# Fetching the rows of expert rounds by token number, in place of a scatter of all tokens and a read-back

### What is the reference?

```python
h = layernorm(h + attention_block(h))            # 576 tokens x 256
logits = h @ Wr + br
idx = argmax(logits, -1)                         # one of 8 experts
gate = softmax(logits)[idx]
for e in range(8):
    y = gelu(h @ W1[e] + b1[e]) @ W2[e] + b2[e]  # 256 -> 1024 -> 256
    out += y * (gate * (idx == e))[:, None]
h = layernorm(h + out)
```

### Which lines change?

The tokens' rows are stored plainly, in token order, by two direct transfers as soon as the payload is complete; row 0 of that tensor is blank. For each round a 0/1 matrix (bfloat16, 576 tokens x 128 slots, made by one VectorE instruction, `ask`) is multiplied on TensorE with the token numbers in two parts (`number`, ten matmuls of one column), which gives for each slot the number of its token, or 0. VectorE turns this into integers (`told`), and GpSimd fetches the 128 rows of the round with one indirect DMA (`fetch`). Rounds 4 to 7 are fetched only if they run. The matrix gather on TensorE is left for round 0 alone; round 1 is now turned from fetched rows like the others. The scatter, the clearing of the 1024 rows and the read-back go, and so does SyncE's wait for the scatter ahead of the spare weights.

```diff
@@ -59,6 +59,8 @@
 RF = FIXED // GP
 RD = -(-SPARE // GP)
 NR = RF + RD
+FIRST = 0
+ASKED = [r for r in range(1, RF)] + [FIRST] + [r for r in range(RF, NR)]
 BW = F + D
 FAR = 4096.0
 EXP_W = KT * F + FT * D
...
@@ -372,10 +379,8 @@
             sp.wait_ge(bias_clear, 1)
             for q in range(3):
                 sp.dma_start(bias[q * SL:q * SL + E, :], eb_d).then_inc(bias_in, 16)
-            sp.wait_ge(zero_ready, 1)
-            sp.dma_start(xs_dram.rearrange("(c p) d -> p c d", p=P),
-                         zero.rearrange("p (o d) -> p o d", o=1).broadcast_to((P, NR, ROW_W)))\
-                .then_inc(rows_cleared, 16)
+            sp.wait_ge(blank_ready, 1)
+            sp.dma_start(tok_dram[0:1, :], blank[:, :]).then_inc(rows_out, 16)
 
             for i, (t0, n) in enumerate(TILES):
                 sp.wait_ge(vt_ready, i + 1)
...
@@ -400,11 +405,12 @@
             for e in range(E - 1, E):
                 sp.dma_start(we[:, e * EXP_W:(e + 1) * EXP_W], we_d[e]).then_inc(we_in[e], 16)
 
+            whole = TOK // P
+            sp.wait_ge(pay_ready, 2)
+            sp.dma_start(tok_dram[1:1 + whole * P, :].rearrange("(i p) c -> p i c", p=P), pay[:, 0:whole, :])\
+                .then_inc(rows_out, 16)
+            sp.dma_start(tok_dram[1 + whole * P:, :], pay[0:TOK - whole * P, whole, :]).then_inc(rows_out, 16)
             n_rounds = rounds_in_use(sp)
-            sp.wait_ge(xs_out, 16 * NT)
-            rows_of = xs_dram.rearrange("(r p) d -> p r d", p=P)
-            sp.dma_start(xr[:, 0:RF, :], rows_of[:, 0:RF, :]).then_inc(xr_in[0], 16)
-            sp.dma_start(xr[:, RF:NR, :], rows_of[:, RF:NR, :]).then_inc(xr_in[1], 16)
 
             def owner(k):
                 return sp.value_load(metai[0:1, k:k + 1], min_val=0, max_val=E - 1)
...
@@ -707,19 +713,30 @@
             last.then_inc(rank_mm, 1)
 
 
-            def gather(r):
+            def number(q):
+                pe.wait_ge(permb_ready, q + 1)
+                dst = bank[5 if q == 0 else 7][:, 2 * P + q:2 * P + q + 1]
+                for i, (t0, n) in enumerate(TILES):
+                    for c in range(2):
+                        last = pe.matmul(dst, permb[0:n, q % 2, i, :], tokb[0:n, i, c:c + 1],
+                                         start=(i == c == 0), stop=(i == NT - 1 and c == 1))
+                last.then_inc(tid_mm, 1)
+
+            def gather():
                 for k in range(KT):
                     for i, (t0, n) in enumerate(TILES):
                         if k == 0 and i in (0, 2):
-                            pe.wait_ge(perm_ready, 2 * r + (1 if i == 0 else 2))
+                            pe.wait_ge(perm_ready, 1 if i == 0 else 2)
                         last = pe.matmul(bank[6 + k][:, 0:P], pay[0:n, i, k * P:(k + 1) * P],
-                                         perm[0:n, i, r * P:(r + 1) * P], start=(i == 0), stop=(i == NT - 1))
+                                         perm[0:n, i, :], start=(i == 0), stop=(i == NT - 1))
                     last.then_inc(gather_mm, 1)
+                    if k == 0:
+                        number(0)
 
             def turn(r):
-                pe.wait_ge(xr_in[r // RF], 16)
-                if r > 2:
-                    pe.wait_ge(turn_ready, r - 2)
+                pe.wait_ge(xr_in[r], 16)
+                if r > 1:
+                    pe.wait_ge(turn_ready, r - 1)
                 for k in range(KT):
                     last = pe.transpose(bank[6][:, k * P:(k + 1) * P], xr[:, r, k * P:(k + 1) * P], ident)
                 last.then_inc(turn_mm, 1)
...
@@ -764,27 +781,34 @@
                 last.then_inc(round_mm, 1)
 
             pe.wait_ge(shift_ready, 1)
-            gather(0)
+            gather()
             pe.wait_ge(mine_ready, 1)
             pe.wait_ge(bias_split, 3)
             up_bias(0)
             pe.wait_ge(gather_ready, KT)
             up(0)
-            gather(1)
+            number(1)
+            number(2)
+            turn(1)
             up_bias(1)
-            pe.wait_ge(gather_ready, 2 * KT)
+            pe.wait_ge(turn_ready, 1)
             up(1)
+            number(3)
+            number(4)
             n_rounds = rounds_in_use(pe)
             turn(2)
             down(0)
             up_bias(2)
-            pe.wait_ge(turn_ready, 1)
+            pe.wait_ge(turn_ready, 2)
             up(2)
+            number(5)
+            number(6)
             turn(3)
             down(1)
             up_bias(3)
-            pe.wait_ge(turn_ready, 2)
+            pe.wait_ge(turn_ready, 3)
             up(3)
+            number(7)
             for r in range(RF, NR):
                 with pe.If(n_rounds > r):
                     turn(r)
...
@@ -998,14 +1021,28 @@
             link(v.tensor_tensor(seat[:, :], row[:, :], seat[:, :], ALU.add))
             link(v.tensor_tensor(row[:, :], seat[:, :], over[:, :], ALU.add))
 
-            def place_rows(r, lo, hi):
-                v.tensor_tensor(perm[:, lo:hi, r * P:(r + 1) * P],
+            def place_rows(lo, hi):
+                v.tensor_tensor(perm[:, lo:hi, :],
                                 row[:, lo:hi].rearrange("p (i o) -> p i o", o=1).broadcast_to((P, hi - lo, P)),
-                                cst("slotno")[:, r * P:(r + 1) * P].rearrange("p (o n) -> p o n", o=1)
-                                .broadcast_to((P, hi - lo, P)), ALU.is_equal).then_inc(perm_ready, 1)
-
-            place_rows(0, 0, 2)
-            place_rows(0, 2, NT)
+                                cst("slotno").rearrange("p (o n) -> p o n", o=1).broadcast_to((P, hi - lo, P)),
+                                ALU.is_equal).then_inc(perm_ready, 1)
+
+            def ask(q, where):
+                if q >= 2:
+                    v.wait_ge(tid_mm, q - 1)
+                v.scalar_tensor_tensor(out=permb[:, q % 2, :, :],
+                                       in0=where[:, :].rearrange("p (i o) -> p i o", o=1).broadcast_to((P, NT, P)),
+                                       scalar=float(-P * ASKED[q]),
+                                       in1=cst("slotno").rearrange("p (o n) -> p o n", o=1).broadcast_to((P, NT, P)),
+                                       op0=ALU.add, op1=ALU.is_equal).then_inc(permb_ready, 1)
+
+            def told(lo, hi):
+                v.wait_ge(tid_mm, hi)
+                v.tensor_copy(tidi[:, lo:hi], bank[5 if lo == 0 else 7][:, 2 * P + lo:2 * P + hi]).then_inc(tid_ready, 1)
+
+            place_rows(0, 2)
+            place_rows(2, NT)
+            ask(0, row)
 
             tb = tmp[:, :].rearrange("p (e j) -> p e j", e=E)
             counts = bank[4][:, NT * E:(NT + 1) * E].rearrange("p (e o) -> p e o", o=1)
...
@@ -1023,16 +1060,8 @@
             link(v.tensor_reduce(away[:, :], first[:, :, :], AX, ALU.add))
             link(v.scalar_tensor_tensor(out=away[:, :], in0=over[:, :], scalar=1.0 / FAR, in1=away[:, :],
                                         op0=ALU.mult, op1=ALU.mult))
-            v.tensor_tensor(rowi[:, :], seat[:, :], away[:, :], ALU.add).then_inc(row_ready, 1)
-
-            def keep_gathered(r):
-                for k in range(KT):
-                    v.wait_ge(gather_mm, r * KT + k + 1)
-                    v.tensor_copy(xeT[:, r, k, :], bank[6 + k][:, 0:P]).then_inc(gather_ready, 1)
-
-            keep_gathered(0)
-            place_rows(1, 0, 2)
-            place_rows(1, 2, NT)
+            link(v.tensor_tensor(pos[:, :], seat[:, :], away[:, :], ALU.add))
+            told(0, 1)
             link(v.tensor_tensor(cnt[:, 2, :], cnt[:, 3, :], cnt[:, 1, :], ALU.add))
             tc = tmp[:, :].rearrange("p (c e) -> p c e", e=E)
             mark(v.tensor_tensor(tc, cnt[:, 2, :].rearrange("p (o e) -> p o e", o=1).broadcast_to((P, GP * RD, E)),
...
@@ -1043,11 +1072,15 @@
             v.tensor_scalar(metai[:, 0:GP * RD], meta[:, :], float(E - 1), None, ALU.min).then_inc(meta_ready, 1)
             v.tensor_scalar(metai[:, GP * RD:GP * RD + 1], more[:, RD:RD + 1], float(RF), None, ALU.add)\
                 .then_inc(meta_ready, 1)
+            for k in range(KT):
+                v.wait_ge(gather_mm, k + 1)
+                v.tensor_copy(xeT[:, 0, k, :], bank[6 + k][:, 0:P]).then_inc(gather_ready, 1)
             v.tensor_scalar(mine[:, RF * P:NR * P].rearrange("p (s n) -> p s n", n=SL),
                             meta[:, :].rearrange("p (s o) -> p s o", o=1).broadcast_to((P, GP * RD, SL)),
                             cst("part"), None, ALU.is_equal).then_inc(slot_ready, 1)
+            ask(1, pos)
+            ask(2, pos)
             n_rounds = rounds_in_use(v)
-            keep_gathered(1)
 
             def turn_hidden(r):
                 for s in range(GP):
...
@@ -1081,11 +1114,20 @@
                 v.tensor_scalar(eout[o], z, st[:, 6:7], st[:, 9:10], ALU.subtract, ALU.mult).then_inc(eout_ready, 1)
 
             turn_hidden(0)
+            told(1, 3)
+            ask(3, pos)
+            ask(4, pos)
             turn_hidden(1)
+            told(3, 5)
```

(79 more changed lines are left out.)

### What does the profiler show before the change?

The page is one execution under the profiler, slowest core; times in us unless marked ns, Lnnn a source line. Parts: engine busy times, 40 slices in busy tenths (PEclk is TensorE's granted clock), DMA queues, the critical chain, the costliest instruction groups (busy, mean ns, idle before and its releaser), DMA issues.

```text
span 207.0 us, 4202 instructions
## 1 busy us (share of the span) xinstructions
PE 170.0 (82%) x1620; PEld 117.1 (57%) x1620; DVE 106.9 (52%) x345; ACT 55.7 (27%) x137; POOL 68.7 (33%) x94
## 2 busy tenths in 40 slices
PE   2999949856887798569999999499999999976630
PEld 2677525445766687356778877486655555542210
DVE  0038494985557759691001688554527438445050
ACT  2013313355343332455540002602113123110000
POOL 3020576893199998870000000036001011010101
PEclk9999988998899999996999999769999999999696
DMA  6999912509993002999969100002699999999100
GB/s 191 319 417 414 291 38 62 141 15 200 278 418 135 0 0 57 402 434 424 437 275 336 73 2 0 0 29 85 217 413 407 424 416 419 418 416 398 50 6 14
DMA packets 11471, 46.95 MB, mean 227 GB/s; under 512 B 1405, under 2 KB 6527, under 8 KB 8120
## 3 DMA queue, kind: packets, MB, share of 16 engines
q1 hardware_dynamic: 10936, 45.45, 58.1%
q0 software_dynamic: 512, 1.19, 1.6%
HBM read 43.80 MB, written 3.03 MB: 226 GB/s over the span
## 4 chain that ended last, share of the span: by engine, by line
PE 50%; POOL 15%; DVE 14%; DMA 14%; issue 4%; SPq 1%; ACT 0%; POOLq 0%; DVEq 0%
PE bank L762 9%; PE bank L677 8%; PE bank L744 8%; DMA expert_w<-we_in 7%; PE bank L666 7%; DMA expert_w<-v_scratch 5%; PE bank L477 4%; POOL expert_w L1279 4%; PE bank L715 4%; POOL expert_w L1269 3%; PE bank L506 3%; DVE expert_w L837 2%; POOL biasb L1281 2%; DVE scr L867 2%; POOL mid L1286 2%
## 5 line engine op out<-in xcount | busy, mean ns | idle before, releaser
L762 PE MATMUL bank<-expert_w,scr 128*32 128x256 f32 x384 | 24.9, 397 | 3.8 <-DMA expert_w<-we_in 3.8
L1305 POOL DMA_INDIRECT out<-res,eti x6 | 5.9, 987 | 53.9 <-DVE res L1081 53.9
L744 PE MATMUL bank<-expert_w,scr 128*32 128x256 f32 x384 | 22.2, 380 | 1.7 <-DMA expert_w<-we_in 1.7
L1298 POOL DMA_INDIRECT chunk_rows<-pay,rowi x5 | 5.4, 1090 | 46.8 <-DVE rowi L1026 45.5
L762 PEld LDWEIGHTS bank<-expert_w,scr 128*32 128x32 f32 x384 | 12.6, 115 | 14.2 <-DMA expert_w<-we_in 5.2
L1201 ACT ACTIVATE scr<-bank 128x256 f32<-128x256 f32 x24 | 9.2, 383 | 40.4 <-PE bank L744 40.4
L477 PE MATMUL bank<-expert_w 128*128 128x256 f32 (+1 forms) x60 | 16.4, 431 | 3.9 <-DMA expert_w<-tokw_in 3.9
L666 PE MATMUL bank<-nT,expert_w 128*128 128x256 f32 (+1 forms) x64 | 17.9, 436 | 0.0
L677 PE MATMUL bank<-w,scr 128*128 128x256 f32 (+1 forms) x80 | 17.6, 380 | 0.0
L744 PEld LDWEIGHTS bank<-expert_w,scr 128*32 128x32 f32 x384 | 11.5, 110 | 10.3 <-DMA expert_w<-we_in 2.7
L677 PEld LDWEIGHTS bank<-w,scr 128*128 128x128 f32 (+1 forms) x80 | 14.3, 180 | 3.2 <-issue 0.3
(11 more groups left out here) (150 smaller groups left out, 282.3 us busy)
## 6 DMA issues: line engine op xcount, KB each, us to landing
expert_w<-we_in SPq DMA_DIRECT2D x8, 2048.0 KB, 16.2
expert_w<-we_in SPq DMA_DIRECT2D x16, 1024.0 KB, 12.6
expert_w<-xT_in SPq DMA_DIRECT2D x6, 288.0 KB, 4.2
expert_w<-v_scratch SPq DMA_DIRECT2D x3, 360.0 KB
chunk_rows<-pay SPq DMA_DIRECT2D x1, 1032.0 KB, 15.0
scr<-chunk_rows SPq DMA_DIRECT2D x2, 516.0 KB, 4.2
expert_w<-w_in SPq DMA_DIRECT2D x1, 1024.0 KB, 10.9
w<-w_in SPq DMA_DIRECT2D x1, 1024.0 KB, 12.3
```

What stands on the lines that cost most here:

```text
L744: last = pe.matmul(bank[s][g * SL:(g + 1) * SL, 0:FG], xeT[:, r % 2, k, s * SL:(s + 1) * SL], w1_of(e, g, k), start=False, stop=(k == KT - 1))
L762: last = pe.matmul(y[s * SL:(s + 1) * SL, 0:D], ehT[:, r % 2, s, j * SL:(j + 1) * SL], w2_of(place(r, s), j), start=False, stop=(j == FT - 1))
```

### What were the times without the change?

| | before |
|---|---|
| median of 3 runs | 208.84 us (206.96 to 209.12) |
| profiled execution, own time | 209.01 us |
| span in the profile | 207.0 us |
| PE busy | 170.0 us (82%) |
| DVE busy | 106.9 us (52%) |
| POOL busy | 68.7 us (33%) |
| DMA moved | 46.95 MB, 227 GB/s mean |
| mean granted TensorE clock | 0.942 |

### What happened to the run time?

Change in run time: +2.9%.

The changed kernel takes 214.66 us (median of four executions, 213.99 to 215.0) against 208.98 us before: a ratio of 1.0289, 95% interval 1.0219 to 1.0359. It is slower, and outside the predicted range. The profiled execution took 215.0 us with a span of 213.1 us.

The account below looks back on a forecast made before the run. The spare-weight stream was taken as the bound. A 2.6 us earlier start and the removed read-back (2.5 to 3.0), largely one gain, less fetches (1.6 to 2), would end it 1 to 1.5 us sooner: 207.6 us, from 205.4 to 209.8.

Parts of the forecast that it names:

- The expert part is bound by the stream of weights: In the expert rounds: 16.8 MB of spare weights, about 40 us at 420 GB/s, set the end; saved TensorE work gains nothing.
- The stream starts 2.6 us sooner: At the first spare-weight load: issue moves from 147.94 to near 145.3, counting 0.35 us for ten small matmuls in the gather.
- Five fetches cost 1.6 to 2 us of the stream: Inside the full weight stream: five fetches of 0.13 MB take 1.6 to 2 us; the removed read-back gives about 2.5 to 3.0.
- Fetches through the full queues land late: In round 2: late rows delay weight loads, a 3 us gap opens, about 210.5 us; slower by over 1% had chance 0.13.
- The rest is unchanged: Behind the last weights: tail unchanged; on TensorE a lost 3.01 us gather and seven number products at 0.35 us roughly cancel.

### Why was the prediction wrong?

Forecast was a gain of about 1.2 us (207.6 us); measured was a loss of 5.7 us (214.66 against 208.98), and of 4.4 us (212.63 against 208.28) when the same kernel was run again. The step that failed is the price of the fetches: the sum took five of them at their bytes, 1.6 to 2 us of the weights' stream, and gave nothing to their landing late or to the slower packets around them.

**The main cause.** The rows of the rounds are now fetched row by row through an indirect transfer, in the middle of a full stream of weight loads. With the same six transfers at the same places made plain reads of consecutive rows (which leaves out the routing, and with it the blank row that all empty slots share), the kernel took 209.38 us against 212.63 us for the changed one and 208.28 us for the one before, all on one chip. The last weights, which set the end, then landed 62.2 us behind the first reduction of the logits (where the routing starts), as they did before the change (62.4), and not at 65.5 or 67.5. So the form of the fetch is worth 3.3 us of a loss of 4.4 there. No execution of the one kernel overlaps with one of the other (208.98 to 211.18 against 211.58 to 214.19), and their mean granted clocks were alike (0.916 and 0.918). The 1.1 us that are left beside the kernel before go with its higher clock, 0.939 in the same comparison: over all comparisons its own executions at 0.925 to 0.927 took 208.28 to 210.02 us, and the plain reads at 0.913 and 0.921 took 209.66 and 208.98. That the clock is their cause is an inference from these pairs and was not tested.

**"The expert part is bound by the stream of weights": right.** TensorE still waits 10.87 us for the last pair of loads, and when its 2.9 us of waiting for round 2's rows were taken away the last weights landed no sooner (65.6 us behind the logits against 65.5).

**"The stream starts 2.6 us sooner": over-sized.** Counted from the logits the first load went out 1.4 us sooner (15.4 instead of 16.8 us). Ten small matmuls were taken at 0.35 us and took 0.45; more than that, the gather around them took 5.50 us instead of 4.70 and the bias matmuls 0.93 instead of 0.55, at a granted clock of 0.51; in the kernel before the gather had 0.61 and the bias matmuls 1.00. The prediction had no term for the clock. In the repeated profile of the same kernel the start was no gain at all (17.0 us).

**"Five fetches cost 1.6 to 2 us of the stream": the mis-sized term.** Five fetches of 0.13 MB were priced by bytes at the stream's own rate. By the records of DMA packets, the five took 2.9 us of all sixteen engines (160, 180, 386, 240 and 482 ns in the mean for 32 packets each), and the 2048 packets of the weights took 41.7 instead of 40.4 us beside them: 4.2 us, where the read-back that went had cost 3.3 us (1024 packets of 51.5 ns). In the repeated profile it was 3.9 us (2.4 and 1.5), and with plain reads 2.2 us (1.7 and 0.5), close to the 1.6 to 2 us forecast. Some fetches were dear because their empty slots all read one blank row: the fetch with the most of them (64 of 128) had packets of 187 to 482 ns in five profiles with the single row, and of 160 to 165 ns in the three with the blanks spread over 128 rows. Spreading them did not by itself bring time back (212.62 us).

**"Fetches through the full queues land late": named as the way to be slower, at 210.5 us, and given too little chance.** The path was as described, a wait of 2.9 us and a gap in the stream; the price was too low, 1.5 us above the 208.98 of the kernel before where 4.4 to 5.7 were lost. Round 2's numbers are turned into indices behind round 0's fourth transpose, so the fetch goes out at 149.37, together with the first weights, and lands 7.71 us later; the first fetch, into idle queues, had landed in 3.0. TensorE needed it after 4.9 us, waited 2.9, and then ran its next product in 5.14 instead of 3.45 us at a mean granted clock of 0.67; the third pair of weights (the first W2 loads) left 29.1 us behind the logits instead of 23.7, and the stream had a gap (262 GB/s from 160 to 165 us). In the repeated profile the wait was 1.4 us, and the product behind it took the same 5.14 us, so a good part of this price is the clock after the wait and not the wait. The Trainium skill (DMA: Bandwidth & Descriptors, section "Queues, rings and completion order") says that a DMA engine takes turns between the queues that have work and changes over only when it has drained a whole packet (there, a group of descriptors) from one of them; the 3.0 us in idle queues and the 7.71 us in full ones are consistent with a fetch that takes turns with the weights, though no row here shows the turns. But the wait was not the whole: with the fetches of rounds 2 and 3 out before the weights it was gone and the kernel still took 212.71 us (ratio to before 1.0146), with the spread blank rows in addition 212.31 us (1.0199). From first issue to last landing the stream did get shorter in these two, 49.2 and 47.5 us against 50.1 and 50.5 in the two profiles of the changed kernel (46.8 with plain reads, 45.6 before), but no gain in the time of the kernel is shown. Which share of the price lies in lateness, which in slow packets, and which in the weights' packets beside them is therefore not settled; only the sum, by the plain reads, is shown.

**"The rest is unchanged": it was not, by a clock that the change does not steer.** In the profile of the changed kernel the attention ran near half clock (0.52) from 55 to 70 us and the logits came 2.9 us later. The same kernel profiled again had the full clock there, and the kernel before did not lose it when its early clear was moved away. So it comes and goes from execution to execution, by nothing that the runs control, and it is part of why the first ratio was 1.0289 and the repeated one 1.0223. What stays open is the second low stretch: in every profile of a kernel with the change the granted clock came back to full only 10.4 to 13.6 us behind the first reduction of the logits, in both profiles without it after 7.3. Putting the ten small matmuls behind the gather instead of into it did not shorten this; the gather took 5.49 us in one piece. The plain reads have the second low stretch too (10.4 us), so it does not set them apart from the changed kernel. Its cause was not found.

### What carries over to other kernels?

Here the fetch into idle queues landed in about 3 us and nothing waited for it; round 2's fetch, issued together with the stream of weights, landed after 6.2 to 7.7 us, and the engine that waited for it delayed the next issue of the stream. So when a bulk scatter and read-back are replaced by fetches on demand, first ask what else is in the queues at the moment of each fetch, and price it by the landings measured under that load. And compare two kernels from a common point in their traces, the granted clock beside it, before a difference is put down to the change.

### What did the runs show of the hardware that was not expected?

- Many rows of one indirect fetch that read the same 1032 bytes of DRAM slowed its packets: 386 ns and 482 ns in the mean with 48 and 64 such rows of 128, against 176 and 160 ns when each slot had a blank row of its own. The size varied: over the five profiles with the single blank row these two fetches took 211 to 400 and 187 to 482 ns, over the three with the rows spread 168 to 177 and 160 to 165 ns.
- An indirect fetch of 128 rows landed in 2.7 to 3.0 us at the soonest, into idle queues, in the eight profiles that have one (a plain read of as many rows in 2.5), and beside the weights in up to 8.0 us in the changed kernel's first profile, with a median of 7.8 us over its six.
- When TensorE had waited for round 2's rows for 2.9 us, and in the repeated profile for 1.4 us, its mean granted clock was 0.67 in the product that followed (5.14 us both times); after a wait of 1.1 us in the kernel with plain reads it was 1.00 (3.45 us).
- The same instructions at the same place (the gather, twenty matmuls) took 4.70 us in both profiles of the kernel before and 5.5 us in all of the kernels with the change, in one piece or in two. The mean granted clock over it was 0.61 in the kernel before and 0.50 to 0.51 in the changed kernel.
